# Rows sorted by leaf with gathers through an inverse list in place of scatters, and one mask product per score unit

### Which function is being tuned?

```python
def layer(x, ctx):                                   # B, S, D = 4, 512, 256
    x = x + tanh(g_xattn) * attention(kv=ctx, q=layernorm(x))    # 16 heads of 16, causal mask
    x = x + tanh(g_ffn) * fff_attention(layernorm(x))
    return x

def attention(kv, q):
    qh, kh, vh = heads(q @ Wq.T + bq), heads(kv @ Wk.T + bk), heads(kv @ Wv.T + bv)
    scores = where(kpos <= qpos, einsum('bhqd,bhkd->bhqk', qh, kh) * 16 ** -0.5, -inf)
    return merge(softmax(scores) @ vh) @ Wo.T + bo

def fff(x, node_w, node_b, w1, b1, w2, b2):          # a tree of 15 nodes, 16 leaves
    cur = 0
    for _ in range(4):                               # each of the 2048 rows goes its own way
        score = einsum('nd,nd->n', x, node_w[cur]) + node_b[cur]
        cur = 2 * cur + 1 + (score >= 0)
    leaf = cur - 15
    return relu(x @ w1[leaf] + b1[leaf]) @ w2[leaf] + b2[leaf]    # 256 -> 64 -> 256

def fff_attention(x):                                # three trees: q, k, v; one head of 256
    q, k, v = fff(x, *q_tree), fff(x, *k_tree), fff(x, *v_tree)
    return softmax(q @ k.T * 256 ** -0.5) @ v        # per batch, all in float32
```

### What was edited?

Two edits. In a score unit, one product with the mask repeated over the unit's heads replaces one product for each head (`exp_unit` has the same edit as the one shown). And the sort is turned round: the normalised rows are stored once, in token order, when each batch is normalised; VectorE splits each row's place into a tile number and a low part, and writes them as one-hot matrices; 16 accumulated products of TensorE (`row_numbers`) invert the list, so that for each place of the sorted order the number of the row is known; and GpSimd gathers 128 rows at a time straight into the ring of four buffers. The places, one-hot matrices, leaf lists and inverse lists of the second and third tree are formed in small steps inside the loop over pairs of slots (`lists`). The second layer's weights of the third tree are loaded leaf by leaf in that loop.

```diff
-    xs_dram = [nc.dram_tensor(f"xs_dram{s}", (B * S, D), F32, kind="Internal").ap() for s in range(SETS)]
+    xs_dram = nc.dram_tensor("xs_dram", (B * S, D), F32, kind="Internal").ap()
...
+        DIGIT = sb("DIGIT", [P, T * SETS], I32)
+        LOW = sb("LOW", [P, T * SETS])
+        SEL = sb("SEL", [P, T * SETS, LEAVES], BF16)
+        IS_LOW = CT[:, :, :].rearrange("p k s -> p (k s)").bitcast(BF16).rearrange("p (t n) -> p t n", n=P)
+        wkf = WKT[:, :, :].rearrange("p k d -> p (k d)").bitcast(BF16)
+        IS_TILE = wkf[:, 0:T * T].rearrange("p (t n) -> p t n", n=T)
+        ID = wkf[:, T * T:3 * T * T].rearrange("p (t a n) -> p t a n", a=2, n=T)
+        ROW = sb("ROW", [P, SETS, T], I32)
+        lane = sb("lane", [P, 1])
+        LANE = sb("LANE", [P, T])
...
+            def store_normed(b):
+                sp.wait_ge(xn_ready, XN2_TURN(b))
+                sp.dma_start(xs_dram[S * b:S * (b + 1), :].rearrange("(t p) d -> p t d", p=P),
+                             XS[:, TB * b:TB * (b + 1), :]).then_inc(xs_out, 16)
+
+            def w2_leaves(s, lo, hi):
+                cols = slice(D * lo, D * hi)
+                sp.dma_start(W2[s][0:HID, cols].rearrange("p (l d) -> p l d", d=D),
+                             trees[s][4][lo:hi].rearrange("l h d -> h l d")).then_inc(w2_in[s], 16)
+                sp.dma_start(W2[s][HID + 1:P, cols].rearrange("p (l d) -> p l d", d=D),
+                             trees[s][4][lo:hi, 1:HID, :].rearrange("l h d -> h l d")).then_inc(w2_in[s], 16)
+
+            def w2_bias(s):
                 sp.dma_start(W2[s][HID:HID + 1, :], trees[s][5].rearrange("(a l) d -> a (l d)", a=1)).then_inc(w2_in[s], 16)
-            for i in range(NP + GXR + 1):
-                for u in loads.get(i, []):
-                    s, n = divmod(u, LOADS)
-                    if u == 0:
-                        sp.wait_ge(pos_y_ready, 1)
-                    sp.wait_ge(xs_out[s], 16 * T)
-                    if u >= GXR:
-                        sp.wait_ge(xt_full, u - GXR + 1)
-                    sp.dma_start(GX[:, u % GXR, :, :],
-                                 xs_dram[s][2 * P * n:2 * P * (n + 1), :].rearrange("(k p) d -> p k d", p=P)
-                                 ).then_inc(gx_in[u % GXR], 16)
-                r = i - GXR - 1
-                if r >= 0:
-                    n = len(slots(r))
-                    sp.wait_ge(y_free, r + 1)
-                    sp.dma_start(ys_dram[r // PAIRS][rows(r), :].rearrange("(k p) d -> p k d", p=P),
-                                 YS[:, r % YSR, 0:n, :]).then_inc(y_out[r % YSR], 16)
+
+            for b in range(B - 1):
+                store_normed(b)
+            sp.wait_ge(exp_full, NU * NG * B)
+            w2_bias(0)
+            w2_leaves(0, 0, LEAVES)
+            store_normed(B - 1)
+            w2_bias(1)
+            w2_leaves(1, 0, LEAVES)
+            sp.wait_ge(pv_done, TB * NG * B)
+            w2_bias(2)
+            for r in range(NP):
+                n = len(slots(r))
+                sp.wait_ge(y_free, r + 1)
+                sp.dma_start(ys_dram[r // PAIRS][rows(r), :].rearrange("(k p) d -> p k d", p=P),
+                             YS[:, r % YSR, 0:n, :]).then_inc(y_out[r % YSR], 16)
+                if r < LEAVES:
+                    w2_leaves(2, r, r + 1)
...
-            pool.wait_ge(xn_ready, XN2_TURN(B - 1))
-            for s in range(SETS):
-                pool.wait_ge(pos_ready, 1 if s == 0 else 2)
+            def gather_x(u):
+
+                s, n = divmod(u, LOADS)
+                if n == 0:
+                    pool.wait_ge(row_ready, s + 1)
+                if u >= GXR:
+                    pool.wait_ge(xt_full, u - GXR + 1)
+                for k in range(2):
+                    nc.gpsimd.indirect_dma_start(
+                        out=GX[:, u % GXR, k, :], out_offset=None, in_=xs_dram[:, :],
+                        in_offset=bass.IndirectOffsetOnAxis(ap=ROW[:, s, 2 * n + k:2 * n + k + 1], axis=0)).then_inc(
+                            gx_in[u % GXR], 16)
+
+            def gather_y(s, t):
+
+                c = t * SETS + s
+                if t == 0:
+                    if s == 0:
+                        pool.wait_ge(pos_y_ready, 1)
+                    for n in range(YSR):
+                        pool.wait_ge(y_out[n], 16 * len(range(n, PAIRS * (s + 1), YSR)))
+                if s < SETS - 1:
+
+                    pool.wait_ge(y_full, min(PAIRS * (s + 1) + 4 + t, NP - 1))
+                nc.gpsimd.indirect_dma_start(
+                    out=y_rows(s, t), out_offset=None, in_=ys_dram[s][:, :],
+                    in_offset=bass.IndirectOffsetOnAxis(ap=POSY[:, c:c + 1], axis=0)).then_inc(
+                        u_in[s][t // TB], 16)
+
+            pool.wait_ge(xs_out, 16 * B)
+            for u in range(2 * LOADS):
+                gather_x(u)
+            for t in range(2):
+                gather_y(0, t)
+            for n in range(LOADS):
+                gather_x(2 * LOADS + n)
+                gather_y(0, 2 + n)
+            for t in range(2 + LOADS, T):
+                gather_y(0, t)
+            for s in range(1, SETS):
                 for t in range(T):
-                    c = t * SETS + s
-                    if s:
-
-                        ahead = t // 2 - 2 if s == 1 else 10 + 3 * t // 4
-                        if ahead > 0:
-                            pool.wait_ge(h_full, ahead)
-                    nc.gpsimd.indirect_dma_start(
-                        out=xs_dram[s][:, :], out_offset=bass.IndirectOffsetOnAxis(ap=POSI[:, c:c + 1], axis=0),
-                        in_=XS[:, t, :], in_offset=None).then_inc(xs_out[s], 16)
-            for s in range(SETS):
-                if s == 0:
-                    pool.wait_ge(pos_y_ready, 1)
-                for n in range(YSR):
-                    pool.wait_ge(y_out[n], 16 * len(range(n, PAIRS * (s + 1), YSR)))
-                for t in range(T):
-                    c = t * SETS + s
-                    if s < SETS - 1:
-
-                        pool.wait_ge(y_full, min(PAIRS * (s + 1) + 4 + t, NP - 1))
-                    nc.gpsimd.indirect_dma_start(
-                        out=y_rows(s, t), out_offset=None, in_=ys_dram[s][:, :],
-                        in_offset=bass.IndirectOffsetOnAxis(ap=POSY[:, c:c + 1], axis=0)).then_inc(
-                            u_in[s][t // TB], 16)
+                    gather_y(s, t)
...
-                for a, h in enumerate(heads):
-                    last = nc.tensor.matmul(ps[:, a, P * i:w], identb[:, :], maskb[:, :], start=False,
-                                            stop=(a == len(heads) - 1), skip_group_check=True)
-                last.then_inc(max_full, 1)
+                nc.tensor.matmul(ps[:, :, P * i:w], identb[:, :], maskb[:, :].unsqueeze(1).to_broadcast([P, len(heads), P]),
+                                 start=False, stop=True, skip_group_check=True).then_inc(max_full, 1)
...
+            def row_numbers(s):
+                pe.wait_ge(id_ready, s + 1)
+                for t in range(T):
+                    last = nc.tensor.matmul(ps_exp[:, 2, 64:64 + 2 * T], IS_LOW[:, t, :],
+                                            ID[:, t, :, :].rearrange("p a n -> p (a n)"), start=(t == 0),
+                                            stop=(t == T - 1), skip_group_check=True)
+                last.then_inc(row_full, 1)
+
+            row_numbers(0)
...
+                if i in ROWS_AT:
+                    row_numbers(ROWS_AT.index(i) + 1)
...
+            def position(lo, hi, step):
+
+                if step == 0:
+                    link(nc.vector.tensor_tensor(rank4[:, :, lo:hi, :], rank4[:, :, lo:hi, :], sel4[:, :, lo:hi, :],
+                                                 ALU.mult))
+                elif step == 1:
+                    link(nc.vector.tensor_reduce(posf[:, :, lo:hi], rank4[:, :, lo:hi, :], AX.X, ALU.add))
+                elif step == 2:
+                    link(nc.vector.tensor_copy(posi[:, :, lo:hi], posf[:, :, lo:hi]))
+                    link(nc.vector.tensor_scalar(digit[:, :, lo:hi], posi[:, :, lo:hi], 7, None, ALU.arith_shift_right))
+                    link(nc.vector.scalar_tensor_tensor(out=low[:, :, lo:hi], in0=digit[:, :, lo:hi], scalar=-float(P),
+                                                        in1=posf[:, :, lo:hi], op0=ALU.mult, op1=ALU.add))
+
+            def one_hot(s, step):
+
+                tile_row = iota_row[:, 0:T].unsqueeze(1).to_broadcast([P, T, T])
+                if step == 0:
+                    link(nc.vector.tensor_tensor(IS_TILE[:, :, :], digit[:, :, s].unsqueeze(2).to_broadcast([P, T, T]),
+                                                 tile_row, ALU.is_equal))
+                    nc.vector.tensor_scalar(ID[:, :, 0, :], IS_TILE[:, :, :], lane[:, 0:1], None, ALU.mult)
+                    link(nc.vector.scalar_tensor_tensor(
```

(133 more changed lines are left out.)

### What does the profiler show before the change?

One profiled execution on the slowest core, in us unless ns is written; L12 is line 12 of the kernel. 1 busy time (PEld: TensorE's weight loads), 2 busy tenths in 40 slices (PEclk: granted clock), 3 DMA queues, 4 the chain that ended last, 5 costly groups with the idle time before them and its releaser, 6 DMA issues.

```text
span 574.5 us, 10146 instructions
## 1 busy us (share of the span) xinstructions
PE 469.5 (82%) x3259; PEld 302.2 (53%) x3259; DVE 340.0 (59%) x965; ACT 204.4 (36%) x420; POOL 139.1 (24%) x165
## 2 busy tenths in 40 slices
PE   3668859979989789899889840099998988899998
PEld 3244335445564356546455520076866865567675
DVE  4925487688566875787575667035656566334333
ACT  2200215446444354455436300034443443323232
POOL 8400330140003400000000006753554344750000
PEclk9867797999999899999899985599999999999999
DMA  8561195043701146001600687466767856441001
GB/s 252 155 204 44 49 221 100 3 147 73 152 2 55 57 95 128 3 2 49 174 3 3 137 171 201 147 195 218 239 224 234 245 167 203 145 114 35 29 18 47
DMA packets 60746, 68.04 MB, mean 118 GB/s; under 512 B 6039, under 2 KB 56020, under 8 KB 60692
## 3 DMA queue, kind: packets, MB, share of 16 engines
q1 hardware_dynamic: 54615, 54.24, 34.9%
q0 software_dynamic: 5152, 12.95, 7.3%
q10 hardware_dynamic: 928, 0.20, 0.2%
HBM read 40.20 MB, written 26.87 MB: 117 GB/s over the span
## 4 chain that ended last, share of the span: by engine, by line
PE 58%; DVE 23%; issue 6%; DMA 5%; POOL 3%; DVEq 2%; ACTq 1%; ACT 1%; SPq 0%; POOLq 0%
DVE MX L1184 6%; PE ps_pv L831 5%; PE ps_exp L813 5%; PE ps_max L792 4%; PE ps_exp L993 4%; PE ps_max L1050 4%; PE ps_max L1008 3%; POOL xs_dram L533 3%; PE ps_a L1021 3%; PE ps_d L753 3%; PE ps_a L1069 2%; PE ps_d L1069 2%; PE ps_d L728 2%; PE ps_d L768 2%; DMA QK<-MT 2%
## 5 line engine op out<-in xcount | busy, mean ns | idle before, releaser
L1184 DVE TENSOR_REDUCE MX<-ps_max 128x1 f32<-128x384 f32 (+3 forms) x176 | 110.8, 640 | 67.5 <-PE ps_max L796 64.8
L645 ACT ACTIVATE PT<-ps_exp 128x512 f32<-128x512 f32 (+1 forms) x176 | 95.1, 559 | 133.1 <-PE ps_exp L818 130.9
L533 POOL DMA_INDIRECT xs_dram<-XS,POSI x48 | 46.8, 974 | 188.7 <-DVE POSI L1411 154.6
L792 PE MATMUL ps_max<-QK 96*128 96x128 bf16 (+3 forms) x256 | 66.0, 310 | 17.3 <-DVE MX L1184 16.9
L813 PE MATMUL ps_exp<-QK 99*128 99x512 bf16 (+3 forms) x256 | 65.2, 308 | 2.9 <-DMA QK<-MT 2.9
L694 ACT ACTIVATE PT<-ps_max,B1T 64x128 f32<-64x128 f32 x93 | 33.8, 364 | 48.9 <-PE ps_max L1008 42.4
L993 PE MATMUL ps_exp<-ident,Q 128*128 128x128 f32 x192 | 27.4, 287 | 28.5 <-DMA Q<-xs_dram 28.5
L831 PE MATMUL ps_pv<-PT,VA 128*32 128x128 f32 (+3 forms) x512 | 49.3, 460 | 0.0
L813 PEld LDWEIGHTS ps_exp<-QK 99*128 99x128 bf16 x256 | 22.7, 100 | 41.6 <-ACT PT L645 15.5
L796 PE MATMUL ps_max<-maskb,identb 128*128 128x128 bf16 x256 | 44.5, 226 | 0.0
L818 PE MATMUL ps_exp<-maskt,identb 128*128 128x128 bf16 x256 | 43.9, 222 | 0.0
(11 more groups left out here) (194 smaller groups left out, 810.5 us busy)
## 6 DMA issues: line engine op xcount, KB each, us to landing
ys_dram<-PARTS SPq DMA_DIRECT2D x45, 256.0 KB, 3.0
QK<-parts_dram SPq DMA_DIRECT2D x36, 256.0 KB, 7.4
parts_dram<-PARTS SPq DMA_DIRECT2D x16, 384.0 KB, 2.5
Q<-xs_dram SPq DMA_DIRECT2D x24, 256.0 KB, 3.6
QK<-parts_dram SPq DMA_DIRECT2D x24, 128.0 KB, 2.7
X<-in_x_dram SPq DMA_DIRECT2D x4, 512.0 KB, 8.4
out_dram<-X SPq DMA_DIRECT2D x16, 128.0 KB, 1.7
XS<-in_ctx_dram SPq DMA_DIRECT2D x3, 512.0 KB, 6.2
```

Source lines behind the costliest of these rows:

```text
L533: nc.gpsimd.indirect_dma_start(out=xs_dram[s][:, :], out_offset=bass.IndirectOffsetOnAxis(ap=POSI[:, c:c + 1], axis=0), in_=XS[:, t, :], i ...
L645: nc.scalar.activation(PT[:, grp % 2, heads[0]:heads[-1] + 1, START[j]:START[j] + w], ps_exp[:, k % EXP_BANKS, 0:w * len(heads)].rearrange ...
L792: nc.tensor.matmul(ps[:, a, :], q_of(b, HG * hg + h, ROWS, P * i, P * (i + 1)), k_of(b, HG * hg + h, ROWS, 0, w), start=(a == 0), stop=Fal ...
L1184: nc.vector.tensor_reduce(MX[:, b % 2, hg, i, heads[0]:heads[-1] + 1], ps_max[:, k % MAX_BANKS, 0:w * len(heads)].rearrange("p (h s) -> p ...
```

### How fast was the old version?

| | us |
|---|---|
| median of 3 runs | 577.79 (574.8 to 578.3) |
| the profiled execution's own time | 576.66 |
| its span in the trace | 574.5 |

### What was predicted before the run?

TensorE was taken as busiest in the first attention and the loop (46.04 of 50 us), VectorE as pacing iterations without transposes. Terms: 577.8 - 1 (masks) - 13 (earlier loop start) + 5 (given back) = about 569 us, range 562 to 576.

### Faster or slower?

The edit hardly moved the run time (-0.46%).

| | before | after |
|---|---|---|
| median | 577.05 us (573.66 to 580.18, 42 runs) | 574.82 us (570.87 to 579.71, 42 runs) |
| span of the profiled execution | 574.5 us | 572.4 us |
| ratio to before, 95% interval | | 0.9954 (0.994 to 0.9969) |

The kernel is faster by 2.2 us, a quarter of the 8.8 us that were forecast.

A forecast was written before the change was run, and what follows sets the result against it.

The forecast's parts named there:

- a gain of 13 us at the start of the slot loop: Between routing and slot loop: first transposes start near 359.5 us instead of 372.3, 13 us earlier.
- 1 us for the masks: First attention: merged mask products save nearly nothing, 1 us for all 160 dropped products, since identity loads are hidden.
- 5 us given back in the loop: Slot loop: iterations without transposes, paced by VectorE, pay some 4 us; products of the inverse lists 1 us.
- room for 15 us of list steps: First 23 loop iterations: most of about 15 us of exposed or new VectorE work fits, VectorE being busy 30.48 of 50 us.
- the gathers keep up: Slot loop: GpSimd needs 2.5 us per pair of tiles, close to TensorE's 2.6 us for an iteration with transposes.
- case for a slower kernel: Slot loop: gathers fall behind 0.6 us in each of 24 loads, VectorE delays every iteration 0.3 us; 583 us.
- a forecast of 7.5: Before the first gather: VectorE's place split and one-hots about 4.5 us, then 16 TensorE products and their reading about 3 us.
- not 5.7: Before the first transposes: two gathers take 2.8 us and a landing 2.9 us.

### Why was the prediction wrong?

The forecast was 569 us, from a gain of 13 us at the start of the slot loop, 1 us for the masks and 5 us given back in the loop. Measured were 574.82 us against 577.05, a ratio of 0.9954. The direction was right and 574.82 lies in the range given, but the gain is a quarter of the forecast one. The step that failed is the term of 5 us for what the slot loop gives back: it is 13.8 us in the traces (a lead of 15.95 us at the first transposes, 2.12 us at the last result copy). That 574.82 still lies in the range is in part luck, as the gain ahead of the loop came out 3 us larger than forecast.

**The main cause** is that the loop gives back nearly all of a lead of 16.0 us. The first transposes start at 356.39 us in place of 372.34, but the last result copy comes only 2.1 us earlier. 8.4 us of that loss were in the order of work on two engines and not in its amount: with the register loads of VectorE moved ahead of each list step, and the third tree's gathers put in two groups of four pairs on GpSimd, the same work ended in a span of 564.0 us instead of 572.4 us, with a median of 565.78 us and a ratio to before of 0.9797 (0.9763 to 0.9831).

**First missed term: a waited-for step on VectorE stops its sequencer.** The prediction reasoned that VectorE is busy only 30.48 of 50 us and has room for 15 us of list steps. But in the iterations without transposes its sequencer set the pace: of the 1.94 us between two result copies in the kernel before, the chain of waits has 0.62 us on copies and the rest on issuing and on loading leaf numbers into registers, and part of the loads ran while copies ran. Most of the list steps are followed by a wait for their own end, and the register loads stood behind this wait. So in one iteration of the changed kernel (387.69 to 391.88 us) copies and step came first, 2.85 us to the step's end, and the loads behind them, 1.34 us to the next result copy: 4.19 us, for a step that is busy 1.37 us. Around pairs 16 to 18, steps of 0.68 us that write the one-hot matrices and that nobody waits for left 1.98 to 2.10 us between result copies. The lead fell from 15.2 to 4.4 us between the pairs of slots 5 and 15. With the loads ahead of the step and nothing else changed, it was 9.6 us at pair 15, and the kernel took 569.5 us, ratio 0.9855 (0.9818 to 0.9892). It still lost 6.2 us between these pairs: the same iteration took 3.28 us, about the sequencer's 1.94 us and the step's 1.4 us together, so a waited-for step there adds its own time even behind the loads. The price of the wait alone was shown in the kernel before (one run each): a copy of one column, busy 0.15 us, cost 35.1 us over 48 iterations when it was waited for (612.37 against 577.24 us) and nothing that can be seen when it was not (576.02 us).

The Trainium skill, in "Perfetto Trace Analysis" (section "DVE / Act Engine Instruction (TENSOR_ADD, Activation, etc)"), has the sequencer free for the next instruction as soon as one is pushed into the wait queue. By that rule the loads run beside the copies, and the trace of before agrees: in it the loads start at 397.12 us while copies run on until 397.5 us.

**Second missed term: one token-order gather ahead of each pair.** The prediction compared 2.5 us of GpSimd for a pair of tiles with 2.6 us of TensorE, and concluded that the gathers keep up. That held for the first two trees, where TensorE waited for no gather after the first. For the third tree a gather of results stands between the pairs, so a pair takes three gathers, 3.75 us against 2.58 us; the prediction put this only into its case for a slower kernel, and not into the forecast. The transposes waited until 455.33 us, one iteration took 6.91 us, and the lead fell from 6.7 to 1.2 us. With the eight pairs in two groups of four and the same 96 gathers, that iteration took 2.58 us and the kernel 569.82 us, ratio 0.9858 (0.9826 to 0.9889). GpSimd did have the room: the last attention started 4.0 us earlier than in the changed kernel (486.67 against 490.70 us).

**What held.** The masks are worth little, as forecast: with them alone in the kernel before the time was 576.35 us, ratio 0.9981 (0.9957 to 1.0004), the spans of the profiled executions differ by 0.3 us, and four masks in one product take the 0.22 us that four products took. The interval allows up to 2.5 us, so the 1 us forecast is neither confirmed nor refuted. The start of the loop moved by 16.0 us where 13 were forecast, which is a second, smaller miss. From the end of the places' reduction (345.35) to the first gather (352.14) are 6.8 us, against a forecast of 7.5; the gathers and the landing took 4.2 us (352.14 to 356.39) and not 5.7, and the routing itself ended 0.8 us earlier than before. This last part is chance: in the three other kernels built on the changed one, with the same code up to there, the same reduction starts between 344.56 and 346.50 us, against 345.74 before. With both orders mended the loop gives back 15.5 us of lead at the first transposes (356.85) against 10.5 us at the end, the size that was forecast, but not its make-up: 6.6 us are lost between pairs 5 and 15 alone and 2.1 regained by pair 32. How the loss divides between VectorE's list steps, the products of the inverse lists and the products that only keep TensorE busy at the start of the loop (ten in both kernels, 3.59 us after and 2.98 before) was not tried and stays open.

The prediction's case for a slower kernel, 583 us, was that token-order gathers between the pairs make the gathers fall behind and that VectorE's steps delay every iteration. It named both waits, but its sum does not come out: 0.6 us in each of 24 loads is 14.4 us, which alone turns 569 into 583 us, and a further 0.3 us in each of 48 iterations would add 14.4 us more.

### What carries over to other kernels?

An engine's busy share does not say whether there is room for more work on it: look at what its sequencer does between the operations. If it loads registers there, each added step whose end is waited for should stand behind those loads, where it still cost its own 1.4 us in the iteration read here; a step of 0.68 us that nobody waited for cost at most 0.16 us here. And where one queue serves two consumers, set the pace of the mixed sequence (here three gathers, 3.75 us) against the consumer that comes first, and let the other one's work fill the time in which the ring is full.

### What did the hardware show beside it?

A copy of one column costs VectorE 0.15 us, but a wait for it ahead of register loads made an iteration of 1.94 us one of 3.1 us (pairs 6 to 9), and over 48 iterations 0.73 us each.

160 weight loads of 0.1 us cost nothing that can be seen (ratio 0.9981, 0.9957 to 1.0004, without them and their products): four products of 128 columns, each with its load, take 0.22 us, 55 ns each, the time of one product of 512, at a granted clock of 1.00 in the stretches shown. The Trainium skill, in "TensorE: Matmul & The Clock Gate" (section "Back-to-back issue gap"), states about 81 ns for each product of 128 columns in a stream with weight loads, and about 56 ns for an isolated one. The stream with weight loads here runs at the second figure and not at the first.
